# Centring the state-space stage's projection weights in a block of its own, with the results kept in DRAM

## The diff under test

The multiplication by the taps and the centring leave `layer2_mamba`, which ran them four times. They are done once in `attend_start`, on TensorE, VectorE and ScalarE, and the results are written to three DRAM buffers. Each pass of `layer2_mamba` loads those in place of the raw weights, and drops the loads of `center`, `w_xbc` and `b_conv`. Its loads are also reordered. `attend_start` now has a scope with its own semaphores, which are cleared at its end, and a barrier there.

```diff
-def attend_start(nc, attend, count):
+def attend_start(nc, attend, count, w, centered):
...
-    with nc.Block() as block:
+    with ExitStack() as stack:
+        s = Scope(nc, "cw", stack)
...
+        loads = [(w_conv, "conv_w"), (w_xbc, "w_xbc"), (b_conv, "conv_b"), (center, "center"), (w_z, "w_z"), (w_dt, "w_dt")]
+        NC = 16 * (len(loads) + 1)
+        to_center = [(w_conv[:, d, i, :], i == KC - 1 and b_conv[:, d, :]) for d in range(2) for i in range(KC)]
+        to_center += [(w_z[:, d, :], False) for d in range(2)] + [(w_dt[:], False)]
+        block = s.block()
+
         @block.sync
         def _(sp):
+            for dst, name in loads:
+                sp.dma_start(dst[:], w[name]).then_inc(S["consts"], 16)
+            sp.dma_start(ones[:], w["ones"][0:1, :]).then_inc(S["consts"], 16)
...
             attend.load(sp, 0)
+            sp.wait_ge(S["centered"], len(to_center))
+            for src, name in ((w_conv, "conv"), (w_z, "z"), (w_dt, "dt")):
+                sp.dma_start(centered[name], src[:]).then_inc(S["kept"], 16)
             for place in places:
                 attend.sync(sp, *place)
+            sp.wait_ge(S["kept"], 48)
+
+        @block.tensor
+        def _(pe):
+            pe.wait_ge(S["consts"], NC)
+            pe.wait_ge(S["weights_ready"], 1)
+            for k, (weights, bias) in enumerate(to_center):
+                if k >= 4:
+                    pe.wait_ge(S["centered"], k - 3)
+                dst = spare[k % 4][:, 0:weights.shape[-1]]
+                ins = nc.tensor.matmul(dst, center[:], weights, start=True, stop=bias is False)
+                if bias is not False:
+                    ins = nc.tensor.matmul(dst, ones[:], bias, start=False, stop=True)
+                ins.then_inc(S["to_center"], 1)
...
         @block.vector
         def _(dve):
+            dve.wait_ge(S["consts"], NC)
+            for d in range(2):
+                for i in range(KC):
+                    nc.vector.tensor_tensor(w_conv[:, d, i, :], w_conv[:, d, i, :], w_xbc[:, d, :], ALU.mult)
+            nc.vector.tensor_scalar(b_conv[:], b_conv[:], 1.0 / P, None, ALU.mult).then_inc(S["weights_ready"], 1)
             for place in places:
                 attend.vector(dve, *place)
 
         @block.scalar
         def _(act):
+            for k, (weights, _) in enumerate(to_center):
+                act.wait_ge(S["to_center"], k + 1)
+                nc.scalar.copy(weights, spare[k % 4][:, 0:weights.shape[-1]]).then_inc(S["centered"], 1)
             for place in places:
                 attend.scalar(act, *place)
...
-def layer2_mamba(nc, xt, w, mark, more):
+def layer2_mamba(nc, xt, w, centered, mark, more):
...
-        loads = [(w_conv, "conv_w"), (w_xbc, "w_xbc"), (center, "center"), (ones, "ones"), (upto, "upto2"),
-                 (behind, "behind2"), (w_z, "w_z"), (w_dt, "w_dt"), (b_conv, "conv_b"), (b_dt, "dt_bias"), (a_log, "A_log"),
-                 (d_half, "D"), (w_out, "w_out"), (norm, "norm_w")]
+
+        loads = [(w_dt, centered["dt"]), (b_dt, w["dt_bias"]), (a_log, w["A_log"]), (upto, w["upto2"]), (behind, w["behind2"]),
+                 (ones, w["ones"]), (w_conv, centered["conv"]), (w_z, centered["z"]), (d_half, w["D"]), (w_out, w["w_out"]),
+                 (norm, w["norm_w"])]
...
             pe.wait_ge(S["consts"], NC)
-            pe.wait_ge(S["weights_ready"], 1)
-            spare = [ps_y, ps_s, ps_bc, ps_t]
-            for k, (weights, bias) in enumerate(to_center):
-                after("centered", k - 3)
-                dst = spare[k % 4][:, 0:weights.shape[-1]]
-                ins = nc.tensor.matmul(dst, center[:], weights, start=True, stop=bias is False)
-                if bias is not False:
-                    ins = nc.tensor.matmul(dst, ones[0:1, :], bias, start=False, stop=True)
-                ins.then_inc(S["to_center"], 1)
-            pe.wait_ge(S["centered"], len(to_center))
...
-            spare = [ps_y, ps_s, ps_bc, ps_t]
-            for k, (weights, _) in enumerate(to_center):
-                after("to_center", k + 1)
-                nc.scalar.copy(weights, spare[k % 4][:, 0:weights.shape[-1]]).then_inc(S["centered"], 1)
...
             dve.wait_ge(S["consts"], NC)
-            for d in range(2):
-                for i in range(KC):
-                    nc.vector.tensor_tensor(w_conv[:, d, i, :], w_conv[:, d, i, :], w_xbc[:, d, :], ALU.mult)
-            nc.vector.tensor_scalar(b_conv[:], b_conv[:], 1.0 / P, None, ALU.mult).then_inc(S["weights_ready"], 1)
```

More of the change, by code:

```diff
@@ L730, in scalar @@
                                           accum_out=self.total[:, at:at + 1]).then_inc(self.prob_ready, 1)
-def attend_start(nc, attend, count):
+def attend_start(nc, attend, count, w, centered):
     attend.tiles(0, count, fresh=True)
     [places] = attend.share(1)
-    with nc.Block() as block:
+    with ExitStack() as stack:
+        s = Scope(nc, "cw", stack)
+        center, ones = s.sb("center", [P, P]), s.sb("ones", [1, P])
+        w_conv, w_xbc, b_conv = s.sb("w_conv", [P, 2, KC, CONV]), s.sb("w_xbc", [P, 2, CONV]), s.sb("b_conv", [1, 2, CONV])
+        w_z, w_dt = s.sb("w_z", [P, 2, DI]), s.sb("w_dt", [P, 2 * NH])
+        spare = [s.ps(f"spare{n}") for n in range(4)]
+        S = {n: s.sem(n) for n in "consts weights_ready to_center centered kept".split()}
+        loads = [(w_conv, "conv_w"), (w_xbc, "w_xbc"), (b_conv, "conv_b"), (center, "center"), (w_z, "w_z"), (w_dt, "w_dt")]
[3 more added lines that the diff above has]
+        block = s.block()
         @block.sync
         def _(sp):
+            for dst, name in loads:
+                sp.dma_start(dst[:], w[name]).then_inc(S["consts"], 16)
+            sp.dma_start(ones[:], w["ones"][0:1, :]).then_inc(S["consts"], 16)
             for k in range(2):
@@ L1291 @@
 KC = 4
-def layer2_mamba(nc, xt, w, mark, more):
+def layer2_mamba(nc, xt, w, centered, mark, more):
     with ExitStack() as stack:
         s = Scope(nc, "l2a" + mark, stack)
-        ident, ones, center = s.sb("ident", [P, P]), s.sb("ones", [P, P]), s.sb("center", [P, P])
+        ident, ones = s.sb("ident", [P, P]), s.sb("ones", [P, P])
         upto, behind = s.sb("upto", [P, 2, P]), s.sb("behind", [P, 2, P])
@@ L1304, in layer2_mamba @@
         w_conv = s.sb("w_conv", [P, 2, KC, CONV])
-        w_xbc, w_z, w_dt = s.sb("w_xbc", [P, 2, CONV]), s.sb("w_z", [P, 2, DI]), s.sb("w_dt", [P, 2 * NH])
-        b_conv, b_dt = s.sb("b_conv", [1, 2, CONV]), s.sb("b_dt", [P, 2 * NH])
+        w_z, w_dt, b_dt = s.sb("w_z", [P, 2, DI]), s.sb("w_dt", [P, 2 * NH]), s.sb("b_dt", [P, 2 * NH])
         a_log, d_half = s.sb("a_log", [P, 2 * NH]), s.sb("d_half", [P, 2 * NH])
@@ L1324, in layer2_mamba @@
         ps_o = ps_t[:, DI:DI + C]
-        names = ("ident_here consts weights_ready to_center centered mv_ready var_ready std_ready normed x_turned x_copied dt_ready "
+        names = ("ident_here consts mv_ready var_ready std_ready normed x_turned x_copied dt_ready "
                  "dt_chain dt_made abs_ready soft_ready dA_ready log_ready cum_ready decay_ready tables_ready "
@@ L1342, in layer2_mamba @@
         inside = lambda n: 0 <= n < END
-        to_center = [(w_conv[:, d, i, :], i == KC - 1 and b_conv[:, d, :]) for d in range(2) for i in range(KC)]
-        to_center += [(w_z[:, d, :], False) for d in range(2)] + [(w_dt[:], False)]
         h = T // LOADS
@@ L1351, in _ @@
             sp.dma_start(ident[:], w["ident"]).then_inc(S["ident_here"], 16)
-            for dst, name in loads:
-                sp.dma_start(dst[:], w[name]).then_inc(S["consts"], 16)
+            for dst, src in loads:
+                sp.dma_start(dst[:], src).then_inc(S["consts"], 16)
             for places in (first_places, *beside):
@@ L2569, in build @@
     heads_out, tokens_out = scratch("heads_out", (B, N, C)), scratch("tokens_out", (B, N, C))
+    centered = {n: scratch("centered_" + n, shape) for n, shape in (("conv", (P, 2, KC, CONV)), ("z", (P, 2, DI)), ("dt", (P, 2 * NH)))}
     weights = aps["l0"] | tables
@@ L2582, in build @@
             start = T - per * (B - 1)
-            attend_start(nc, attend, start)
+            attend_start(nc, attend, start, aps["l2a"] | tables, centered)
             with nc.Fori(0, B - 1) as b:
@@ L2591, in build @@
                 layer1_phases(nc, x, heads_out, tokens, first_weights, b, "", next(places))
-                layer2_mamba(nc, tokens, aps["l2a"] | tables, "", next(places))
+                layer2_mamba(nc, tokens, aps["l2a"] | tables, centered, "", next(places))
                 layer2_experts(nc, tokens, aps["l2f"] | tables, "", next(places))
@@ L2598, in build @@
             layer1_phases(nc, x, heads_out, tokens, first_weights, B - 1, "z", alone)
-            layer2_mamba(nc, tokens, aps["l2a"] | tables, "z", alone)
+            layer2_mamba(nc, tokens, aps["l2a"] | tables, centered, "z", alone)
             layer2_experts(nc, tokens, aps["l2f"] | tables, "z", alone)
```

## What the kernel has to compute

```python
def _ln_t(v, eps=1e-5):
    m = jnp.mean(v, axis=-1, keepdims=True)
    s = jnp.var(v, axis=-1, keepdims=True)
    return (v - m) / jnp.sqrt(s + eps)

def _mamba3(x, in_proj, conv_w, conv_b, A_log, dt_bias, D, norm_w, out_proj):
    zxbcdt = x @ in_proj
    z, xbc, dt = jnp.split(zxbcdt, [D_INNER, D_INNER + CONV_DIM], axis=-1)
    xp = jnp.pad(xbc, ((0, 0), (K - 1, 0), (0, 0)))
    conv = sum((xp[:, i:i + l, :] * conv_w[:, i] for i in range(K))) + conv_b
    xbc = jax.nn.silu(conv)
    ...
    dt = jax.nn.softplus(dt + dt_bias)
    A = -jnp.exp(A_log)
    y = _ssd(xh, dt, A, Bm, Cm) + xh * D[None, None, :, None]
    ...
    return yn @ out_proj
...
t = t + _L2_attn_ref(_ln_t(t), ...)    # _mamba3 forward, and backward over the reversed tokens
```

## The kernel as it stood

| | before |
|---|---|
| time, median of 3 | 9420.39 us (9415.83 to 9422.3) |
| the profiled execution's own time | 9425.85 us |
| its span | 9424.0 us |
| PE busy | 7288.2 us (77%) |
| DVE busy | 5633.4 us (60%) |
| POOL busy | 5013.5 us (53%) |
| ACT busy | 3124.6 us (33%) |
| mean granted TensorE clock | 0.861 |
| stretch 2428 to 2485 us (start of a looped pass) | PE busy 35.12, DVE 39.48, ACT 18.45, POOL 0.00 us |
| stretch 2485 to 2700 us (its steps) | PE busy 211.12, DVE 189.13, POOL 157.78 us |

### One profiled run, no edit

How to read it: one execution, slowest core, us unless ns; L and a number is a source line. 1 busy time by engine, 2 the same in 40 slices (tenths; PEclk the granted TensorE clock), 3 DMA queues, 4 the chain that set the end, 5 groups by cost and what they waited for, 6 DMA issues and landing times. The chain is left out here.

```text
span 9424.0 us, 92407 instructions
## 1 busy us (share of the span) xinstructions
PE 7288.2 (77%) x25600; PEld 3847.5 (41%) x25600; DVE 5633.4 (60%) x10172; ACT 3124.6 (33%) x9060; POOL 5013.5 (53%) x5182
## 2 busy tenths in 40 slices
PE   8182828269697698777967978699679798989966
PEld 3031313124464343335643433366434345654434
DVE  3366666556798755667987556689865304552053
ACT  3121212111354243214533432155234204544431
POOL 0577777767576576775766767667667301210000
PEclk9595969679798899888978989799789898989977
DMA  0436363543222234432222344312223410000026
GB/s 27 144 105 178 104 178 103 162 137 127 75 75 77 79 110 127 137 114 69 77 73 88 111 128 142 109 61 78 80 88 111 89 43 13 1 3 1 1 54 206
DMA packets 568768, 868.12 MB, mean 92 GB/s; under 512 B 231360, under 2 KB 392232, under 8 KB 564656
## 3 DMA queue, kind: packets, MB, share of 16 engines
q0 software_dynamic: 223776, 611.36, 21.2%
q1 hardware_dynamic: 344464, 250.60, 9.1%
HBM read 775.68 MB, written 85.93 MB: 91 GB/s over the span
## 5 line engine op out<-in xcount | busy, mean ns | idle before, releaser
L641 POOL DMA_INDIRECT att_got<-table,att_rec x4644 | 4478.1, 964 | 2164.9 <-issue 1294.2
L709 DVE TENSOR_REDUCE att_raw<-att_prod 128x64 f32<-128x2304 f32 x256 | 1049.8, 4101 | 26.9
L682 DVE TENSOR_TENSOR att_prod<-att_got,att_ps 128x2304 f32<-128x2304 f32 x256 | 653.4, 2552 | 602.6 <-DMA att_got<-table,att_rec 575.8
L993 PE MATMUL l_ring<-l_img,l_taps 128*128 128x512 f32 (+2 forms) x2160 | 808.9, 610 | 106.9 <-DMA l_taps<-in_l_phase_taps_dram 102.6
L2055 PE MATMUL l3a_ps_s<-l3a_xT 128*128 128x512 f32 x1536 | 790.7, 597 | 26.5 <-PEq L2054 26.5
L2068 PE MATMUL l3a_ps_o<-l3a_E,l3a_xn 128*128 128x512 f32 x1536 | 785.1, 593 | 0.0
L2103 ACT ACTIVATE l3a_E<-l3a_ps_s,l3a_shift 128x512 f32<-128x512 f32 x768 | 527.4, 687 | 600.9 <-ACTq L2102 600.5
L703 DVE TENSOR_TENSOR att_prod<-att_got,att_ps 128x2304 f32<-128x2304 f32 x256 | 653.7, 2554 | 25.3 <-DVE att_ps L698 3.3
L685 DVE TENSOR_REDUCE att_dots<-att_prod 128x72 f32<-128x2304 f32 x256 | 652.9, 2550 | 6.8
L729 ACT ACTIVATE att_prob<-att_logit,att_top 128x9 f32<-128x9 f32 x512 | 149.8, 295 | 1313.8 <-ACTq L726 1312.0
L993 PEld LDWEIGHTS l_ring<-l_img,l_taps 128*128 128x128 f32 (+2 forms) x2160 | 337.4, 191 | 578.7 <-issue 445.9
(11 more groups left out here) (785 smaller groups left out, 13292.0 us busy)
## 6 DMA issues: line engine op xcount, KB each, us to landing
att_got<-table,att_rec POOLq DMA_INDIRECT x4662
l3m_w<-in_l3f_weight_dram SPq DMA_DIRECT2D x32, 1024.0 KB, 7.9
table<-l0b_xt SPq DMA_DIRECT2D x96, 256.0 KB, 5.3
att_rec<-records SPq DMA_DIRECT2D x129, 154.0 KB, 2.3
l_taps<-in_l_phase_taps_dram SPq DMA_DIRECT2D x12, 1344.0 KB, 6.2
records<-l0b_rec SPq DMA_DIRECT2D x12, 1232.0 KB, 13.2
l_taps<-in_l_phase_taps_dram SPq DMA_DIRECT2D x12, 960.0 KB, 5.3
table<-l0a_xt SPq DMA_DIRECT2D x32, 256.0 KB, 3.9
```

Source lines behind the costliest of these rows:

```text
L641: pool.indirect_dma_start(self.got[half][:, at, :], None, self.table, bass.IndirectOffsetOnAxis(ap=self.rec[k][:, row:row + 1].bitcast(U32 ...
L682: nc.vector.tensor_tensor(by_group, keys, q.unsqueeze(2).to_broadcast([P, 2, 4 * K2, HC]), ALU.mult).then_inc(self.scored, 1)
L709: nc.vector.tensor_reduce(raw, by_group.rearrange("p g n f -> p g f n"), AX.X, ALU.add).then_inc(self.weighted, 1)
L993: return nc.tensor.matmul(banks[half][:], taps[m % 2][part, block_row * k + i, :], img[level % 2][part, g, y:y + HALF, xx:xx + W], start=s ...
```

## Measured

Run time stayed within half a per cent, down by 0.35%.

The changed kernel takes 9393.66 us (median of 8 runs, 9386.32 to 9395.07) against 9422.40 us of the kernel before (8 runs, 9415.83 to 9433.0). The ratio is 0.9965, with a 95% interval of 0.9956 to 0.9975: faster by 24 to 41 us. The forecast was 9388 us, within 9375 to 9403.

A forecast was written before the change was run, and what follows sets the result against it. Each state-space pass was held by its weight preparation, as steps wait for the dt products. 9420.4 less 42.6 gross plus 8.5 for the new block gave near 9386; likeliest 9388 us, range 9375 to 9403.

The forecast's parts named there:

- A looped pass gains 10.4 us: Looped state-space passes: dt sum starts near 2466.2, not 2476.61, VectorE's attention ending last; 10.4 us each, three times, 31 us.
- The last pass gains 11.4 us: Last state-space pass, no attention on VectorE: the clock estimate alone is taken off 13.8, leaving 11.4 us.
- this 2.4 us: The dt products on TensorE: an estimated 2.4 us added for weight loads at the lower clock.
- The centring's own price, 13.8 us: Last pass, ahead of the dt products, which waited until 7873.27: 13.8 us from which the clock estimate is taken.
- The new block costs 8 to 9 us once: Start of attention: seven weight loads ahead of the first record delay gathers 6 to 8 us, plus clearing and barrier.
- 1 us for clearing semaphores and a barrier: New block: one more clearing of semaphores and barrier costs about 1 us, once.
- a gross gain of 42.6: All four state-space passes: looped passes' 31 us and the last pass's 11.4 us, gross 42.6 us.
- a cost of 8.5: The new block's one-time cost, 8 to 9 us, entered in the sum as 8.5.
- The way to the other side: Attention's gathers govern looped passes; only the last gains 11 us, start costs up to 15: 9425 us; slower: 0.04.

## Review

### Why the prediction was right, and where its terms were off

**The main cause.** In the kernel before the state-space stage's dt products waited for TensorE and ScalarE to centre the projection weights, in each of four passes, and everything behind them waited too. With the centring made once, a looped pass fell from 589.7 to 580.1 us (three times 9.66) and the last from 566.95 to 551.68: 44.3 us. A block that was added once gave 6.8 of it back, and the median fell by 28.7 us, from 9422.4 to 9393.7. With the looped passes alone put back as they were, they took 589.7 us again and the time was 9414.1 us against 9393.7. With only TensorE's and ScalarE's centring put back, the passes grew by 7.0 us in the loop and 9.7 at the end, and the time was 9416.5 us. With only VectorE's products by the taps and their loads back, they grew by 2.7 and 0.05 us and the time was 9391.2.

**A looped pass gains 10.4 us, because VectorE's attention becomes the later one: right in mechanism, 0.7 us too large.** From the pass's start to the dt sum (the one that reads the dt products) it took 48.52 us before and 38.36 after, 10.16 less, and the sum then followed VectorE's reduction (its end at 2468.67 us) and not the products (2465.34). VectorE's wait for ScalarE fell from 4.64 to 0.95 us, as forecast. Of the 10.16 us the pass kept 9.66. TensorE's products started 13.9 us sooner, and 3.8 of these could not be used.

**The last pass gains 11.4 us: mis-sized, it gained 15.3.** The prediction took off 13.8 us of centring and added 2.4 us to the dt products for weight loads at the lower clock. The step that failed is this 2.4 us, for which it gave no row, and no run shows it. The 13.24 us measured before already held the lower clock: it was granted at 0.52 of 2.4 GHz over them, so nearly all of them ran at 1.2 GHz. In the changed kernel the looped passes ran them wholly at 0.50, in 13.66 us: 0.3 to 0.4 more and not 2.4. In the last pass they began at 2.4 GHz, with the granted clock at 1.00 over the first 3 us, and took 10.81 us. So the products ran 2.4 us faster there where they were forecast 2.4 us slower, and started 14.3 us sooner; 1.5 us of this went again in and behind the first step, whose products for x took 4.67 us where they had taken 2.85. The level at their start is not the change's doing alone: of five traces with this last pass, three had products of 10.8 us and a pass of 551.7. With the first record's load moved ahead of the weights, and with the looped passes put back as they were, the products ran at 0.50 in 13.66 us, and the pass took 553.6 and 552.2 us: still 13.4 and 14.8 less than before. The Trainium skill's page "TensorE: Matmul & The Clock Gate", in its part 1, "The HAM clock gate", says that the clock has two levels set by how busy TensorE has lately been, and that the change falls at a different place from run to run; the five traces agree.

**The centring's own price, 13.8 us, was a chain and not a sum of work.** It was 2.33 us of waiting for VectorE, and then 11.5 us of centring, of which the first 5.3 ran at 1.2 GHz. With the wait gone and the centring kept it took 8.8 us at 2.4 GHz in the last pass, and 9.1 in a looped one. The prediction called the whole stretch centring; it took the 13.8 us whole from the timeline, which is why its sum needed none of this.

**The new block costs 8 to 9 us once: right in kind, a little too large.** The prediction let the first record's load wait behind seven loads of weights, 6 to 8 us, and added 1 us for clearing semaphores and a barrier. The first gather (the first of GpSimd's indirect loads for attention) came 10.10 us behind the block's first issue, where it had come after 3.28: 6.8 us. With the first record's load moved ahead of the weights it came after 3.24 us, and the time was 9384.4 us. The products, copies and stores of the block, its semaphores and its barrier cost next to nothing: from the first gather to the next stage's first load it took 124.5 and 125.0 us in two traces of the kernel before, and 124.9 in both of the changed one. The Trainium skill's page "DMA: Bandwidth & Descriptors", under "Queues, rings and completion order", says that on each DMA engine descriptors are consumed in ring order; the traces agree: 2.3 MB queued ahead held the record up, and the same 2.3 MB queued behind it did not.

**A term that was missing: the experts' stage behind each looped pass.** No line of it changed, and over two traces of the changed kernel it took 228.2 us on average, against 226.3 over three traces with the looped passes as before: 5.5 us over three passes. It varies with the granted clock: over 40 us of its middle the clock was 0.96 before, 0.87 after, and 0.96 again in the run whose first such stage took 224.9 us. This was not forecast. When the looped passes were put back, the three stages took 226.2, 227.1 and 226.1 us, with the new block still there. Behind other shortened passes they took 229.1 us on average (the record's load moved), 228.7 (the centring back) and 226.4 (the products by the taps back, passes 7 us shorter). So a shorter pass mostly went with a longer stage behind it, but not always, and what ties the two stays open.

**The sum.** 44.3 less 6.8 less 5.5 is 32.0 us; the spans of two traces of each kernel differ by 31.8 on average (9420.9 and 9389.1), and the medians of eight runs by 28.7. The forecast's own terms, a gross gain of 42.6 and a cost of 8.5, give 34.1, and it then put the likeliest time 2 us above its sum without a reason. It was near partly by luck, because its errors were against each other: the last pass was put 3.9 us too low and the block 1.7 too dear, while the three looped passes were put 2.2 us too high and the 5.5 us of the stage behind them were left out.

**The way to the other side, with attention's gathers setting the looped passes, did not occur.** GpSimd starts its share of the steps when the tables are ready, so it moved with them: its first work came 65.5 us behind the start of a looped pass before and 55.4 after, and its gathers kept their spacing of 1.25 us in the new block.

### What to carry to other kernels

Work on constants that sits between a stage's input and its first products can cost far more in every pass than its busy time: here 20 us less of TensorE's busy time went with 44 us less of stages. Read such a gain from start to start of the released instruction, then look for the engine that ends next, which here kept 3.8 of each 13.9 us. When constants are moved beside other work, issue that work's own first load ahead of the constants' loads; it was worth 6.8 us here.

### What the hardware showed that was not expected

- A gap of 2.33 us ahead of the centring went together with 1.2 GHz over its first 5.3 us; the same products straight behind the transposes ran at 2.4 GHz in the last pass (8.8 us against 11.5), and nearly so in a looped one (9.1 us). Where TensorE waited, the work behind the wait was thus 2.3 to 2.7 us longer too. No run put the wait back alone, so that the wait caused this is not shown.
- The dt products (64 products of 8 columns, each with a load of 128 by 128 weights) kept TensorE busy without a gap for 13.7 us, and the granted clock stayed at 0.50; in the last pass of the changed kernel's trace it fell from 1.00 to 0.50 while they ran. At 1.2 GHz about 15 of them went in 3 us, at 2.4 GHz 28, as the windows on these instructions show. The first fence is from a looped pass and the second from the last pass of the changed kernel (busy us and number of PE and PEld, then PEclk, DMA share, GB/s):

```profile
2454.68:2457.68 3.00, 3.00 (x15) 3.00 (x16) 0.50 0.00 0
2457.68:2460.68 3.00, 3.00 (x15) 3.00 (x16) 0.50 0.00 0
```

```profile
7842.57:7845.57 3.00, 3.00 (x28) 3.00 (x28) 1.00 0.02 5
7845.57:7848.57 3.00, 3.00 (x17) 3.00 (x16) 0.52 0.00 0
```

- A stage whose code and order did not change moved by 2 us, another by up to 8 (layer 1, 512 to 520 us) and its last, unlooped pass by 16 (391.9 to 407.8 us), between traces. The passes of the changed stage repeat within 0.2 us between traces of one kernel, so with differences of this size the stage's length says more than the kernel's time.
